# Grouped-query attention on one core: where the low halves of the output and query weights are made

**Profile.** The page is one execution under the profiler, slowest core; times in us unless marked ns, Lnnn a source line. Parts: engine busy times, 40 slices in busy tenths (PEclk is TensorE's granted clock), DMA queues, the critical chain, the costliest instruction groups (busy, mean ns, idle before and its releaser), DMA issues. The chain is left out here.

```text
span 1813.5 us, 26474 instructions
## 1 busy us (share of the span) xinstructions
PE 1620.5 (89%) x8164; PEld 1242.8 (69%) x8164; DVE 986.8 (54%) x2614; ACT 902.2 (50%) x1876; POOL 1001.3 (55%) x1138
## 2 busy tenths in 40 slices
PE   5697899998769998589999999999999999979996
PEld 4486555545547886467878788787878778757884
DVE  5561555552656236655556565655555555565235
ACT  2112555652221231477677777767677776731230
POOL 2252455541221443478787877878788776812533
PEclk9798798988879999899999999999999999989998
DMA  2200000000133933344454353443534344463834
GB/s 84 95 5 3 2 3 2 3 3 1 37 141 151 345 129 105 96 102 105 115 106 114 79 139 84 104 116 93 123 88 125 80 96 91 87 227 124 315 123 133
DMA packets 312096, 180.24 MB, mean 99 GB/s; under 512 B 281895, under 2 KB 283767, under 8 KB 309568
## 3 DMA queue, kind: packets, MB, share of 16 engines
q1 hardware_dynamic: 300160, 152.81, 30.3%
q0 software_dynamic: 11840, 26.25, 4.6%
HBM read 111.08 MB, written 22.54 MB: 74 GB/s over the span
## 5 line engine op out<-in xcount | busy, mean ns | idle before, releaser
L1320 POOL TENSOR_TENSOR st_prob<-st_prob,st_rinv 128x512 f32<-128x512 f32 x256 | 269.0, 1052 | 170.9 <-DVE st_rinv L1382 170.9
L1324 POOL TENSOR_TENSOR st_plane<-st_prob,st_plane 128x512 f16<-128x512 f32 x256 | 306.3, 1207 | 0.3 <-ACT st_plane L1242 0.3
L1242 ACT ACTIVATE st_plane<-st_prob 128x512 f16<-128x512 f32 x256 | 161.2, 630 | 133.0 <-POOL st_prob L1320 132.9
L1258 ACT ACTIVATE st_prob<-st_score,st_nmax 128x512 f32<-128x512 f32 x256 | 175.2, 684 | 54.9 <-DVE st_nmax L1389 52.9
L1389 DVE TENSOR_REDUCE st_nmax<-st_score 128x1 f32<-128x512 f32 x256 | 175.0, 684 | 41.6 <-PE st_score L108 38.7
L2024 DVE CUSTOM_DVE_ANT_0 st1b_dump<-st1b_score,st1b_maskrow 128x128 f32<-128x128 f32 (+3 forms) x256 | 112.6, 486 | 98.0 <-PE st1b_score L1722 71.4
L1237 ACT ACTIVATE st_pthi<-st_plane_t 128x512 fp32r<-128x512 f16 x256 | 159.5, 623 | 3.3 <-DMA st_plane_t<-st_plane 3.2
L1367 DVE TENSOR_TENSOR st_olo<-st_outp,st_ohi 128x512 fp32r<-128x512 f32 x64 | 44.3, 692 | 203.6 <-ACT st_ohi L1246 203.6
L1363 DVE CAST st_ptlo<-st_plane_t 128x512 fp32r<-128x512 f16 x256 | 153.2, 599 | 2.4 <-DMA st_plane_t<-st_plane 2.3
L1879 ACT ACTIVATE st1b_slabs<-st1b_across 128x512 f32<-128x512 f32 (+1 forms) x192 | 90.6, 526 | 90.9 <-PE st1b_across L1741 69.3
L106 PE MATMUL st_outp<-st_pthi,st_vhi 128*128 128x512 f32 x256 | 105.1, 410 | 21.1 <-ACT st_pthi L1237 20.2
(11 more groups left out here) (379 smaller groups left out, 4062.4 us busy)
## 6 DMA issues: line engine op xcount, KB each, us to landing
st_raw<-in_moe_w SPq DMA_DIRECT2D x40, 768.0 KB, 8.0
sorted_outs<-st_ln_xn SPq DMA_DIRECT2D x62, 256.0 KB, 3.1
st_qraw<-in_gqa_q SPq DMA_DIRECT2D x8, 1024.0 KB, 5.3
st_oraw<-in_gqa_o SPq DMA_DIRECT2D x8, 1024.0 KB, 5.2
rows<-st_ln_xn SPq DMA_DIRECT2D x2, 2048.0 KB, 9.3
st_kvraw<-in_gqa_kv SPq DMA_DIRECT2D x8, 512.0 KB, 3.9
st_plane_t<-st_plane SPq DMA_TRANSPOSE x256, 2.8
st1a_raw<-in_w_attn SPq DMA_DIRECT2D x3, 1024.0 KB, 5.5
```

Source lines behind the costliest of these rows:

```text
L1242: act.activation(plane[t][:, 0:T], prob[:, t, :], ACT.Copy).then_inc(upper_ready, 1)
L1258: act.activation(prob[:, t, :], score[t][:, :], ACT.Exp, bias=nmax[:, slot:slot + 1], accum_out=rsum[:, slot:slot + 1]).then_inc(exp_ready, 1)
L1320: pool.tensor_tensor(prob[:, t, :], prob[:, t, :], rinv[:, slot:slot + 1].broadcast_to([P, T]), ALU.mult).then_inc(norm_ready, 1)
L1324: pool.tensor_tensor(plane[t][:, T:2 * T], prob[:, t, :], plane[t][:, 0:T], ALU.subtract).then_inc(lower_ready, 1)
```

**Starting point.**

| what | before |
|---|---|
| time of the profiled execution | 1815.23 us |
| span of it | 1813.5 us |
| TensorE matmuls busy | 1620.5 us, 89% |
| TensorE busy, 1062 to 1166 us (about one group) | 101.22 of 104 us, granted clock 1.00 |
| VectorE, ScalarE, GpSimd busy there | 61.27, 74.38, 82.63 us |
| start to start of two matmuls that wait for nothing, there | 0.23 us |
| L1314, output weights, low halves on GpSimd | 32 pieces, 43.2 us, 1386 ns each |
| L1314, query weights, low halves, in this sublayer's loop | 31 pieces, 40.1 us, 1294 ns each |
| TensorE idle before `st_sbank` at L106, for GpSimd's `owlo` | 9.0 us |
| TensorE idle before `st_outp` at L106, for ScalarE's `pthi` | 20.2 us |

**Task.**

```python
def _L1_attn_ref(x, wq, wk, wv, wo):
    groups = N_HEADS // N_KV_HEADS                      # 4
    q = (x @ wq.T).reshape(b, s, N_HEADS, HEAD_DIM).transpose(0, 2, 1, 3)
    k = (x @ wk.T).reshape(b, s, N_KV_HEADS, HEAD_DIM).transpose(0, 2, 1, 3)
    v = (x @ wv.T).reshape(b, s, N_KV_HEADS, HEAD_DIM).transpose(0, 2, 1, 3)
    qg = q.reshape(b, N_KV_HEADS, groups, s, HEAD_DIM)
    scores = jnp.einsum('bhgqd,bhkd->bhgqk', qg, k) * HEAD_DIM ** (-0.5)
    attn = jax.nn.softmax(scores, axis=-1)
    out = jnp.einsum('bhgqk,bhkd->bhgqd', attn, v)
    return out.transpose(...).reshape(b, s, N_HEADS * HEAD_DIM) @ wo.T

x = x + _L1_attn_ref(_layernorm(x), wq, wk, wv, wo)
```

**Change tried.** The odd pieces of the output weights get their low halves on VectorE, behind the addition of unit 4, and the even pieces stay on GpSimd; a second semaphore counts the odd ones, and the load of the next output weights and the output projection wait for both. The splits of the query weights, high and low, move one unit later: pieces 0 to 2 in units 5 to 7, and piece 3 in unit 0 of the group that uses it.

```diff
@@ sync
-                    wait(sp, wlo_ready[k], pieces[k] * (g + 1))
+                    if k == "o":
+                        wait(sp, odd_owlo_ready, G1 // 2 * (g + 1))
+                    wait(sp, wlo_ready[k], (G1 // 2 if k == "o" else pieces[k]) * (g + 1))
@@ tensor
                         if b == 0 and t == 0:
-                            wait(pe, wlo_ready["o"], G1 * g + head + 1)
+                            wait(pe, odd_owlo_ready if head % 2 else wlo_ready["o"], G1 // 2 * g + head // 2 + 1)
@@ scalar
-                        if u >= 4 and not final(g):
-                            split_hi("q", g + 1, u - 4)
+                        if u == 0 and not opening(g):
+                            split_hi("q", g, G1 - 1)
+                        if u >= 5 and not final(g):
+                            split_hi("q", g + 1, u - 5)
@@ gpsimd
-                        if u >= 4 and not final(g):
-                            split_lo("q", g + 1, u - 4)
+                        if u == 0 and not opening(g):
+                            split_lo("q", g, G1 - 1)
+                        if u >= 5 and not final(g):
+                            split_lo("q", g + 1, u - 5)
                         if u == 4:
-                            for piece in range(G1):
+                            for piece in range(0, G1, 2):
                                 split_lo("o", g, piece)
@@ vector
+                def odd_split_lo(g, piece):
+                    wait(dve, whi_ready["o"], G1 * g + piece + 1)
+                    dve.tensor_tensor(col(wlo["o"], piece, C), col(raw["o"], piece, C), col(whi["o"], piece, C), ALU.subtract).then_inc(odd_owlo_ready, 1)
...
                             add(g, u)
+                        if u == 4:
+                            for piece in range(1, G1, 2):
+                                odd_split_lo(g, piece)
                         if u >= 1:
                             out_lo(g, u - 1)
```

More of the change, by code:

```diff
@@ L1004, in gqa_stage @@
         wlo_ready = {k: s.sem(f"{k}wlo_ready") for k in parts}
+        odd_owlo_ready = s.sem("odd_owlo_ready")
         q_ready, qhi_ready, qlo_ready = s.sem("q_ready"), s.sem("qhi_ready"), s.sem("qlo_ready")
```

**Outcome.** The edit saved 0.53% of the run time.

| | before | after |
|---|---|---|
| median of 14 runs each | 1812.22 us (1805.8 to 1821.56) | 1804.65 us (1794.36 to 1808.66) |
| ratio | | 0.9947, 95% interval 0.993 to 0.9965 |
| profiled execution, span | 1813.5 us | 1798.1 us |
| attention loop, first to last start of a scores matmul | 755.2 to 1573.5: 818.2 us | 751.2 to 1559.2: 808.0 us |

By the ratio the kernel became faster by 0.53%, which is 9.6 us of 1812; the two medians lie 7.6 us apart. The loop in which the change acts is 10.2 us shorter in the two traces. The spans differ by 15.4 us, since the identical stages ahead of the loop took 4.1 us less in the second profile, and those behind it 1.1 us. Over the six kernels of this study, which all have the same code ahead of the loop, it starts between 751.2 and 756.2 us; so the loop's length is read from here on, and not the span.

What follows compares the result with a forecast made beforehand. TensorE was taken to bound the attention, losing about 3.9 us in unit 5 of each group. Eight groups by 2.0 us, a little less in the last, made 15 us: 1799 us, between 1791 and 1808.

Steps and rivals of the forecast that it cites:

- TensorE bounds the attention: Attention loop: matmuls start every 0.23 us almost throughout; only unit 5 of each group loses time, about 3.9 us.
- the 2.4 us of the output projection: Unit 5: TensorE's loss from going at the pace of GpSimd's output pieces, some 2.4 us, was to go.
- about 2 us come back in each group: Unit 5: about 2 of the 3.9 us lost return; the rest turns into a longer wait for `pthi`.
- a little less: Last of the eight groups: gains a little less than the 2.0 us of the others.
- VectorE's two pieces: Odd output pieces, about 0.7 us each, fall into VectorE's idle time behind ScalarE's 2.18 us of high halves.
- 0.5 to 1 us earlier: Unit 5: ScalarE sheds 0.5 us, so `out_hi`, the next maxima and the reciprocal come about 0.5 to 1 us earlier.
- The new limit: Unit 5: the reciprocal, at 1030.2, limits once GpSimd is free at about 1028.0.
- the 9.0 forecast: Unit 5: the first `plane` was to come at about 1031.2 on the trace's clock instead of 1033.18.
- the query piece in unit 0: Unit 0: the query piece moved there fits into idle time of GpSimd.
- The rival told beside the forecast: VectorE's slow pieces delay unit 5's softmax chain 2 us or more, piece 3 delays unit 0: 1818 us; no separate chance.

**Why the prediction was right or wrong.**

The main cause of the measured outcome: the gain of 0.53% (ratio 0.9947; medians 1812.2 and 1804.7 us) is that of the query split alone. With only the query splits moved the kernel took 1799.2 us (ratio 0.9935, interval 0.9908 to 0.9962, which the 0.9947 of the whole change lies in), and its attention loop, from the first to the last start of a scores matmul, 808.3 us, against 818.2 before and 808.0 with the whole change. With only the output weights halved it took 1813.6 us (ratio 1.0009). The half on VectorE gives back what it saves, since VectorE and GpSimd hold each other up while both subtract: the two pieces on VectorE took 2.77 us together, and 1.74 us when GpSimd's were cut to one column.

- Forecast: 1799 us between 1791 and 1808, faster by over 0.5%. Measured 1804.65, and a ratio of 0.9947 whose interval, 0.993 to 0.9965, leaves open whether the gain is over 0.5%. The direction held, the gain forecast (15 us) was 1.6 times the 9.6 us of the ratio, and twice the 7.6 us between the medians. That the time still lies within the range is in part luck: of the two parts that were to bring the gain, one brought nothing.
- That TensorE bounds the attention and only unit 5 of each group loses time held. Outside unit 5 nearly all matmuls kept their 0.23 us (0.31 us is the longest in unit 0, before and after), and the distance in unit 5 between the last query matmul and the first values matmul fell from 6.96 to 5.74 us in the third group, from 5.89 to 4.46 in the first group.
- That the 2.4 us of the output projection goes held by itself: TensorE's wait for GpSimd's output pieces fell from 9.0 us to nothing over the loop. But it brought nothing, as the values behind it wait for a later event; the wait for `pthi` rose from 20.2 to 27.4 us. With the query move alone TensorE still waits 4.2 us for those pieces, and the loop is as long.
- That about 2 us come back in each group was too much: it was 1.22 us in six groups (7.3), 1.43 in the first, and nothing in the last (4.51 us before and after), where "a little less" was forecast. Before the change the last group has no query split in unit 4, so it gets only the output half and shows inside the changed kernel what that half is worth. The three add up to 8.7 us. In three groups of the kernel before and in two of the changed one TensorE also ran for a stretch at the lower level of its clock, each time 1.3 us longer; that is one less. Together that is 10.0 of the loop's 10.2 us.
- The step that failed: VectorE's two pieces, about 0.7 us each, were to fall into idle time behind ScalarE's high halves. They took 1.39 us each, 2.77 together, and ended 1.28 us after ScalarE's output copy was ready. So the first maximum of unit 5 started 5.93 us after the unit's first matmul, later than before (5.29), where 0.5 to 1 us earlier was forecast. With GpSimd's pieces cut to one column VectorE's pair took 1.74 us, the maximum came at 4.88 and the loop fell to 798.0 us; with VectorE's own cut to one column, 4.93 and 798.3 us. Of the 10 us by which these loops are shorter some 7 lie in unit 5, about 1 us in each of seven groups, and the rest is that TensorE's clock fell behind no unit 5. With GpSimd's pieces cut the distance there was 4.70 us, 2.26 less than in the kernel before, which is about the 2 us forecast. The size forecast for a piece was right with GpSimd's pieces cut (0.69 us for the second one), and wrong beside them.
- The new limit was to be the reciprocal, at 1030.2, that is 8.0 us into the unit. It came at 7.85, nearly as forecast, though from a later maximum: VectorE's `ptlo` casts took 0.41 us, where the first one before took 1.31 beside GpSimd's long run of pieces. The limit was another, and so the first `plane` copy came 9.68 us into the unit, not at the 9.0 forecast: ScalarE's chain from the first maximum. In each of the four kernels that halve the output pieces 3.75 us pass from the first maximum to the first `plane` copy, spent on exponentials and `pthi` copies in program order. So each tenth of a us by which VectorE's pieces delay the first maximum delays the values.
- That the query piece in unit 0 fits into idle time held: in unit 0 of the six groups in the middle the longest distance between two matmuls is 0.31 us, as before the change.
- The rival told beside the forecast, VectorE's pieces slow beside GpSimd, was the true mechanism, but at a smaller price: it took back all that the output half brings, not the gain of the query move as well.

On the mechanism: the traces show one engine waiting for the other, rather than both going on at a lower rate. With VectorE's pieces cut to a single column, that tiny subtraction still took 0.53 or 0.74 us, and in all seven groups it ended 0.02 us after the GpSimd subtraction that had started before it. With only the output half made, a GpSimd query piece that started 0.04 us ahead of VectorE's first piece took its full-speed 1.29 us, and the VectorE piece took 1.79. In the whole change the pieces end in turn: after the end of the other engine's piece VectorE needs another 0.55 us and GpSimd another 1.15 to 1.17, each time a little less than the shortest piece of its kind, 0.69 and 1.28. So the four pieces took 3.93 us from the first start (1018.19) to the last end (1022.12), of which the first 0.5 us lay beside the tail of another GpSimd subtraction; one after the other at their shortest they would take 3.94. And VectorE's instructions with an operand in PSUM, the low half of the output (0.68) and the maximum (0.68), had the same length beside GpSimd's pieces as elsewhere.

The Trainium skill, page "SBUF — State Buffer", section "Who interferes with whom", says that a VectorE instruction with two SBUF inputs contends with a GpSimd instruction that reads SBUF, that the shared ports are locked and not divided, and that one with at most one SBUF input outside the two-port modes doesn't contend. By that rule such subtractions gain nothing from running side by side; the traces agree but for some 0.13 us a piece, with 1395 and 1748 ns a piece in the mean against 692 and 1278. The four pieces do end sooner than the 5.41 us that GpSimd took for them alone, but the time is then spent in front of VectorE's maximum.

**What to carry to other kernels.**

Moving work to an engine with idle time can be worth nothing where that engine has to take turns with the one it helps, as VectorE and GpSimd did here with subtractions of operands in SBUF: price the moved piece beside the other engine's work, not alone, and look at what stands behind it in program order. When a change has two parts, read which of them moves the last-ending wait: here a 1.3 us subtraction taken out of the burst in each group was worth 10 us over the loop, and four pieces shared out were worth nothing. A wait that vanishes from the profile, like the 9.0 us for the output pieces, is only a gain if the next wait doesn't grow by as much.

**What was not expected of the hardware.**

A subtraction of 128x512 float32 elements, both operands in SBUF, took VectorE 0.69 us beside a GpSimd left with one column, and up to 1.81 us beside GpSimd's full pieces (with the output half alone: mean 1736 ns over 16); GpSimd's own went from 1.28 to 1.75 us. Even one column took VectorE up to 0.74 us while GpSimd was subtracting.

The length of a wait of TensorE doesn't alone decide what it costs. In the kernel with the output half alone a wait of 2.61 us was followed by a granted clock of 0.63 and 0.52 in the next two windows of 2 us (1.2 GHz for most of them), in six of eight groups, about 1.3 us more each time. In the whole change a wait of nearly the same length, 2.56 us, was followed by a lower clock in two groups and by a clock of 1.00 in the third and others. And in the kernel before, a wait of 1.3 us behind three of at most 0.5 us was followed by a mean clock of 0.57 to 0.61 over the next 4 us in three groups, and by 1.00 in the fourth group, whose waits were as long. What tells these apart was not tried.
